# Causal attention after a linear layer: the maxima that stood between the two values products of a batch are issued behind them

## What was changed

The maxima whose turn falls ahead of the second values product of a batch (that of an odd key tile) are not issued there; they are issued ahead of the step that follows it in the plan, with that step's own. What is computed, and the order of the maxima among themselves, stays the same.

```diff
@@ stage3_plan @@
     plan, done, turns = [], 0, []
     for k, s in enumerate(main):
         goal = max(done, min(goals[k], limit[k])) if k < len(limit) else len(maxima)
+        if s[0] == "pv" and s[3] % 2:
+            goal = done
         if s[0] == "dn":
             goal = min(goal, done + 2)
         for u in maxima[done:goal]:
```

## The program it belongs to

```python
# layer 1, after x = x + L0_attn(xn) + L0_ffn(xn); xn = layernorm(x)
q = (xn @ W_q.T).reshape(b, s, 16, 16).transpose(0, 2, 1, 3)
c_kv = xn @ W_dkv.T
k = (c_kv @ W_uk.T).reshape(b, s, 16, 16).transpose(0, 2, 1, 3)
v = (c_kv @ W_uv.T).reshape(b, s, 16, 16).transpose(0, 2, 1, 3)
scores = jnp.einsum('bhqd,bhkd->bhqk', q, k)
scores = jnp.where(causal, -jnp.inf, scores)      # keys after the query
attn = jax.nn.softmax(scores / np.sqrt(16), axis=-1)
ctx = jnp.einsum('bhqk,bhkd->bhqd', attn, v).transpose(0, 2, 1, 3).reshape(b, s, d)
x = x + ctx @ W_o_w.T + W_o_b + L1_ffn(xn)
```

## Baseline

| | before |
|---|---|
| median of 3 runs | 953.98 us (953.58 to 954.11) |
| the profiled execution | 954.48 us, span 952.8 us |
| PE (TensorE) busy | 850.6 us, 89% of the span |
| DVE (VectorE) busy | 670.6 us, 70% |
| ACT (ScalarE) busy | 420.9 us, 44% |
| POOL (GpSimd) busy | 236.4 us, 25% |
| mean granted TensorE clock | 0.964 of full speed |

### Profiler output for the unedited kernel

How to read it: one execution, slowest core, us unless ns; L and a number is a source line. 1 busy time by engine, 2 the same in 40 slices (tenths; PEclk the granted TensorE clock), 3 DMA queues, 4 the chain that set the end, 5 groups by cost and what they waited for, 6 DMA issues and landing times. The chain is left out here.

```text
span 952.8 us, 17035 instructions
## 1 busy us (share of the span) xinstructions
PE 850.6 (89%) x5944; PEld 551.9 (58%) x5944; DVE 670.6 (70%) x1576; ACT 420.9 (44%) x624; POOL 236.4 (25%) x280
## 2 busy tenths in 40 slices
PE   4688989889848898989799999999999999999997
PEld 3478778788746787776544444444444444444445
DVE  5653755737667766657577888888888888898723
ACT  3231332314123222323245654566755666666683
POOL 2751643626234423332110110001000111100011
PEclk9899989999878999999889999999999999999999
DMA  9000000000045211154322431413202321331001
GB/s 309 11 0 1 0 1 1 1 1 1 1 159 201 93 66 68 66 139 137 100 58 68 98 76 31 106 45 78 57 23 62 95 69 49 75 78 49 20 3 45
DMA packets 30338, 60.63 MB, mean 64 GB/s; under 512 B 3568, under 2 KB 12528, under 8 KB 29232
## 3 DMA queue, kind: packets, MB, share of 16 engines
q1 hardware_dynamic: 30256, 59.54, 22.2%
HBM read 40.65 MB, written 18.74 MB: 62 GB/s over the span
## 5 line engine op out<-in xcount | busy, mean ns | idle before, releaser
L1260 DVE TENSOR_REDUCE mxp<-bank 128x1 f32<-128x512 f32 x384 | 248.0, 686 | 38.1 <-PE bank L813 34.3
L1002 ACT ACTIVATE pr<-pairA 128x1024 f32<-128x1024 f32 (+1 forms) x160 | 150.2, 939 | 162.1 <-PE pairA L833 148.8
L853 PE MATMUL bank<-pr,vv 128*32 128x256 f32 (+1 forms) x2304 | 194.4, 382 | 0.9 <-ACT cxT L1012 0.9
L1405 POOL TENSOR_SCALAR_AFFINE_SELECT pr<-pr 128x256 f32<-128x256 f32 x128 | 50.5, 406 | 427.0 <-ACT pr L1002 427.0
L1265 DVE CUSTOM_DVE_ANT_0 junk<-bank,cmask 128x128 bf16<-128x128 f32 (+3 forms) x256 | 118.9, 487 | 40.1 <-PE bank L813 38.7
L1002 ACT ACTIVATE pr<-pairB 128x1024 f32<-128x1024 f32 (+2 forms) x160 | 135.9, 849 | 6.5 <-PE pairB L833 6.5
L813 PE MATMUL bank<-ks,qs_early 63*128 63x512 f32 (+3 forms) x264 | 91.5, 437 | 5.6 <-DVE mxp L1260 3.0
L853 PEld LDWEIGHTS bank<-pr,vv 128*32 128x32 f32 x2304 | 52.0, 109 | 72.3 <-issue 49.2
L813 PEld LDWEIGHTS bank<-ks,qs_early 63*128 63x128 f32 x264 | 41.6, 187 | 57.8 <-issue 55.7
L813 PE MATMUL bank<-ks_late,qs_late 63*128 63x512 f32 (+2 forms) x200 | 71.2, 421 | 3.4 <-DVE mxp L1260 2.0
L1362 POOL TENSOR_TENSOR hT<-hr,hT 128x512 fp32r<-128x512 f32 x36 | 46.3, 1288 | 97.4 <-ACT hT L920 97.4
(11 more groups left out here) (164 smaller groups left out, 1383.0 us busy)
## 6 DMA issues: line engine op xcount, KB each, us to landing
scr_q<-qks SPq DMA_DIRECT2D x24, 256.0 KB
scr_k<-qks SPq DMA_DIRECT2D x24, 256.0 KB
qs_early<-scr_q SPq DMA_DIRECT2D x44, 126.0 KB
ks_late<-scr_k SPq DMA_DIRECT2D x10, 512.0 KB
ks<-scr_k SPq DMA_DIRECT2D x8, 384.0 KB
ks_late<-scr_k SPq DMA_DIRECT2D x8, 384.0 KB
ks<-scr_k SPq DMA_DIRECT2D x6, 512.0 KB
qs_late<-scr_q SPq DMA_DIRECT2D x20, 126.0 KB
```

The source lines that it names most:

```text
L853: mm = pe.matmul(bank[0][32 * c:32 * c + 32, lo - hf * 2 * P:2 * P], vv[:, kt, 2 * p + e, :], pr[:, g % 4, e, lo:(hf + 1) * 2 * P], start= ...
L1002: act.activation(pr[:, g % 4, :, off:], gu[g % 2][:, :, off:], ACT.Exp, scale=QK_SCALE)\
L1260: dve.tensor_reduce(to, scores[:], AX_X, ALU.max).then_inc(S["mx_red"], 1)
L1405: pool.affine_select(out=square, in_=square, compare_op=ALU.is_ge, fill=0.0, base=0, pattern=[[0, 2], [1, P]], channel_multiplier=-1).then ...
```

## Expected

TensorE was taken to bound stage 3 until VectorE is full. Of the 48 to 54 us to be gained, 60%, about 30 us, was counted on, giving 924 us, between 908 and 948 us.

## Measured

Change in run time: +0.58%.

The changed kernel takes 960.18 us (median of 15 runs, 954.56 to 965.02) against 954.11 us for the kernel before, measured beside it: a ratio of 1.0058 with a 95% interval of 1.0036 to 1.0080. It is slower by 0.6%, outside the range of 908 to 948 us. The profiled execution took 964.15 us, with a span of 962.4 us. The ratios in this document compare the means of the runs and leave out a few that took some 2% longer at a lower granted clock, as the one of 974.88 us of the kernel before did.

A forecast was written before the change was run, and what follows sets the result against it.

The forecast's parts named there:

- That TensorE sets the pace, so that its saved time counts: In stage 3 TensorE is busy 96%, VectorE 85%, ScalarE 60%; time taken off TensorE counts until VectorE is full.
- That two values products in a row take 1.00 us instead of 1.14: In each stage 3 batch, two adjacent values products take 1.00 us instead of 1.14, saving about 0.14 us.
- That the maximum between costs 0.43 us and only about 0.2 us elsewhere, so that TensorE saves 0.37 us in each of 145 batches, 54 us: A maximum moved beside its own kind or scores saves 0.23 us; with the pair's 0.14, 0.37 us per batch, about 54 us.
- That VectorE has about 48 us of room: VectorE idles about 15% of stage 3, some 48 us if 40 us of waits are carried over 425 us; this caps the gain.
- That five banks smooth the bunch, so that 60% of the gain comes through, 30 us: Five banks partly smooth bunched maxima and a hole of about 1 us; 60% of 48 to 54 us, about 30 us, remains.
- That the strongest way to the other side is this very hole and bunch, with 960 us: VectorE idles 0.4 us per batch, TensorE waits for banks; batches of 2.85 us, kernel about 960 us; chance of slower 0.12.

## Review

### Why the prediction was wrong

In short: the change does save TensorE time, but VectorE does not take the maxima any faster in bunches, and TensorE's saved time turns into idle time. With VectorE's reductions cut short the same change was worth 28.8 us; with full reductions it was worth nothing. The 0.6% of loss on top comes from one query block.

**That TensorE sets the pace, so that its saved time counts.** Half right. TensorE was busy 96% of the time from 650 to 750 us, but it was not alone in setting the pace. With the reductions of the maxima cut to 128 columns, and no other edit, the kernel before falls from 954 to 934 us. A matmul for a maximum goes to one of three PSUM banks and waits until VectorE has reduced what lay there, and both engines were close to their limit (96% and 85% busy).

**That two values products in a row take 1.00 us instead of 1.14.** Right: in the changed kernel the 16 matmuls of such a pair start at 666.61 us and the next matmul at 667.61 us.

**That the maximum between costs 0.43 us and only about 0.2 us elsewhere, so that TensorE saves 0.37 us in each of 145 batches, 54 us.** Mis-sized. By the kernel's own plan 140 batches have maxima between their two values products, 194 maxima in all. With short reductions, where VectorE hardly holds TensorE up, the change gained 28.8 us, 0.21 us for each of the 140. The pair accounts for 0.14 of that; what is left for the new place of the maxima is about 0.07 us per batch instead of 0.23, an estimate from these numbers. By it a maximum costs some 0.38 us in its new place, little below the 0.43 of its old one. In that run TensorE still waits some 6 us for the reductions of maxima (under 1 us without the change), so 28.8 us is a lower bound for what TensorE saves.

**That VectorE has about 48 us of room.** The sum mixed two sizes: 15% of 425 us is 64 us, and the 48 us carry over only VectorE's waits for the maxima. Neither came to bear, by the next step.

**That five banks smooth the bunch, so that 60% of the gain comes through, 30 us.** This is the step that failed. There are three banks, which I had misread, and nothing comes through: at the full clock a step (one pair of heads) of the third query block takes 16.42 us before and 16.58 us after, while TensorE's busy time in four steps falls from 64.48 to 60.80 us. The mean idle share of VectorE (15%) was taken as room to fill. It is not room at any one moment: reducing 512 columns takes 0.69 us, a pair with the maximum ahead of it is a hole of about 1.4 us between two maxima (0.43 + 1.00, an estimate), and behind it come two or three at once. By the plan, maxima stand three or more in a row 14 times before and 49 times after. VectorE idles 0.94 us at one such pair, and then TensorE waits 0.64 us for a bank. That it is the time of VectorE's reductions that ate the gain is shown by the two kernels with short ones: there the change is worth 28.8 us, with full reductions nothing. Placing the same maxima ahead of the pair did not mend it (956.98 us, a ratio of 1.0043), so the order of hole and bunch is not what matters. That a ring of more banks would cover them is argued: the number of banks was never varied.

**That the strongest way to the other side is this very hole and bunch, with 960 us.** The mechanism is real and the time was met, but by luck, as its sum does not hold. It foresaw a loss of 0.05 us in every batch. In truth the batches outside the second query block lose nothing that can be measured: with the change in all steps but those of the second block the ratio is 1.0007 (0.9985 to 1.0029).

**What makes the kernel slower.** The main cause of the 0.6% lies in the second query block (j = 1, the first that stage 3 works on), 32 of the 160 batches. With the change there alone the kernel takes 964.52 us, a ratio of 1.0120 (1.0071 to 1.0169). In the profiled executions 3.6 of the 9.6 us are lost at the start of stage 3 and 5.1 us in the last step of that block. In both places TensorE's granted clock is lower than before: 0.50 instead of 0.84 of full speed from 480 to 490 us, 0.79 and 0.52 instead of 1.00 and 1.00 from 570 to 590 us. In the second place that is the lower of its two levels, 1.2 instead of 2.4 GHz, for some 13 us. Ahead of this fall TensorE had waited for banks three times in six us (0.30, 0.20 and 0.24 us), and from 570 to 576 us it was busy 4.95 of 6 us. A pair of values products then took 1.81 us instead of 1.07:

```profile
575.30 0.47 PE L815 MATMUL bank<-ks,qs_early 63*128 63x512 f32 x1 [0.24 <-DVE mxp L1262]
575.70 1.81 PE L855 MATMUL bank<-pr,vv 128*32 128x256 f32 x16
577.44 1.22 PE L815 MATMUL bank<-ks,qs_early 63*128 63x512 f32 x3
```

The Trainium skill, "TensorE: Matmul & The Clock Gate", Part 1, says that the clock follows how busy the engine has been and has just these two levels. The trace agrees on the levels: in stretches of 2 us the clock is 1.00 up to 574 us, 0.50 from 576 to 588 us and 1.00 again from 590 us. The same part of the Trainium skill says, under "A second HAM failure mode: psum-queue depth-cycling", that short idle times at cycling banks can make it fall. The trace fits that without showing it, as said below.

The timed runs lose clock too: the median granted clock of the kernel after is 0.957, of the kernel before 0.962 and of the kernel with the change in j = 1 alone 0.952. At the same clock the two lie closer together: at 0.957 one run of before took 958.1 us and three of after 958.5 to 960.6 us, at 0.962 four of before 952.7 to 955.0 us and two of after 954.6 and 955.6 us. So most of the 6 us goes with the lower clock, and 1 to 2 us do not.

How sure this is: that the loss comes from j = 1 is shown by the two partial kernels. How the change lowers the clock there is not shown. At the start of stage 3 the clock had fallen in the kernel before as well (0.67 from 470 to 480 us), and it differed already from 472 to 476 us (0.87 and 0.50), ahead of the first values product, where both kernels issue the same work. The first values product starts at 476.42 us before and at 477.41 us after, so 1.0 of the 3.6 us lay ahead of anything that the change moves. At the second place the kernel with the change in j = 1 alone fell in the same way, behind bank waits of 0.30, 0.20 and 0.25 us, and the changed kernel with short reductions, which has the pairs there too but fewer waits, kept 1.00 from 490 to 620 us. That speaks for the waits and against the pairing itself. But waits alone do not do it: in the step from 544.84 to 557.30 us TensorE waited 0.51, 0.66, 0.57 and 0.30 us for banks and was busy 10.41 of 12.46 us, and the clock stayed at 1.00. What sets off the fall stays open. That step took 12.46 instead of 11.29 us by plain waiting, but others of the block won time back, and the six steps between the first copy of a finished context and the seventh lose 0.2 us together.

### What to carry to other kernels

A busy share below 100% on the second engine is no promise that it can take a denser stream: count the buffers between the two engines, from the line that assigns them, and compare the longest stretch without a hand-over, and the bunch behind it, with what these buffers hold. Interleaving a producer's hand-overs evenly can be worth as much as the time that grouping saves; here grouping was worth 28.8 us when the reader was quick, and nothing when it was not. And look at the granted clock by short stretches before pricing new small waits on TensorE, above all where the kernel changes from one phase to the next.

### What the runs showed of the hardware

Behind a values product (weights 32 wide, four groups side by side) the load of 128-wide weights begins only after 0.41 us of idle time. One values product takes 0.57 us from start to next start and two in a row 1.00 us, so one change of form and back costs about 0.14 us, an estimate from these two. The Trainium skill, "TensorEngine Tiling (Array Packing)", under "Key Properties", says that a change of the tiling mode drains the engine. The trace agrees, by the 0.41 us in front of the load at 667.61 us.

Behind a few waits of 0.2 to 0.3 us for banks, TensorE's clock was at half for some 13 us at one place (from 576 to 589 us). It did not fall everywhere that such waits stand: from 650 to 750 us, where the same batches wait in the same way, it stayed at 1.00, and so it did from 544.84 to 557.30 us behind longer ones (0.51, 0.66, 0.57 and 0.30 us).

TensorE showed 8 us of waits for the reductions of maxima in the kernel before, and yet shorter reductions alone made the kernel 20 us faster: the waits that the profile shows understate here how much VectorE held TensorE up.
